# Graph message passing: one product of each batch is made by GpSimd instead of DVE

### What does this kernel compute?

```python
s = xj[:, :64]
v = xj[:, 64:].reshape(e, 32, 3)
m0 = s @ Wm_ss * dist * INV8 + jnp.einsum('eui,ei->eu', v, r_vec) @ Wm_vv * (INV_SQRT3 * INV_SQRT32)
m1 = (s @ Wm_sv)[:, :, None] * r_vec[:, None, :] * INV8 + jnp.einsum('eui,uw->ewi', v, Wm_vs) * dist[:, :, None] * INV_SQRT32
...
agg = jax.ops.segment_sum(msg, row, num_segments=n)
```

### What does the change do?

The product `r_t` leaves DVE's `batch` and is made in GpSimd's stream, for batch q - 2 after the four gathers of batch q. It signals on a semaphore of its own, `s_rt`; the summing on PE waits for it, and so does DVE before it overwrites the batch's attributes.

```diff
-        s_rho = sem("outer_products_ready")
+        s_rho = sem("rows_compared")
+        s_rt = sem("outer_products_ready")
...
+            def outer_products(q, r, at):
+                pool.wait_ge(s_xg[r], at)
+                g.tensor_tensor(r_t[r].rearrange("p j (i w) -> p j i w", i=3), spread(feat[r][:, :, T_AT:T_AT + V], 2, 3),
+                                spread(attr_of[r][:, :, 0:3], 3, V), ALU.mult).then_inc(s_rt, 1)
+
             for r in range(RING):
                 gather(r, r, first=True)
+                if r > 1:
+                    outer_products(r - 2, r - 2, 16 * LANE)
             with pool.Fori(1, BATCHES // RING) as i:
                 for r in range(RING):
                     gather(i * RING + r, r)
+                    outer_products(i * RING + r - 2, (r - 2) % RING, i * 16 * LANE + (0 if r < 2 else 16 * LANE))
+            for r in (RING - 2, RING - 1):
+                outer_products(BATCHES - RING + r, r, BATCHES // RING * 16 * LANE)
...
                     dve.wait_ge(s_xd, q - RING + 1)
                     dve.wait_ge(s_rho, q - RING + 1)
+                    dve.wait_ge(s_rt, q - RING + 1)
...
                     dve.wait_ge(s_grp, 2 * q - 2 * RING + 2)
-                v.tensor_tensor(r_t[r].rearrange("p j (i w) -> p j i w", i=3), spread(f[:, :, T_AT:T_AT + V], 2, 3),
-                                spread(attr_of[r][:, :, 0:3], 3, V), ALU.mult)
                 v.tensor_tensor(hot[r], spread(iota1[:, :], 1, LANE), spread(row_of[r], 2, P), ALU.is_equal).then_inc(s_rho, 1)
...
                 pe.wait_ge(s_xd, q + 1)
+                pe.wait_ge(s_rt, q + 1)
```

### What did one profiled run look like?

The page is one execution under the profiler, slowest core; times in us unless marked ns, Lnnn a source line. Parts: engine busy times, 40 slices in busy tenths (PEclk is TensorE's granted clock), DMA queues, the critical chain, the costliest instruction groups (busy, mean ns, idle before and its releaser), DMA issues.

```text
span 3722.8 us, 83283 instructions
## 1 busy us (share of the span) xinstructions
PE 3095.6 (83%) x18620; PEld 2409.9 (65%) x18620; DVE 3403.0 (91%) x7488; ACT 2150.0 (58%) x7984; POOL 2449.3 (66%) x2242
## 2 busy tenths in 40 slices
PE   5699976767756779998888998899999888999887
PEld 4477743333336667777777777777777777777764
DVE  7688999999965559999999999999999999999988
ACT  4245569999962335555555555555555555555554
POOL 3011147777766777777777777777777777777760
PEclk9977877787778999999999999999999999999998
DMA  3011111111136666666565566656666555655671
GB/s 139 7 44 47 47 38 47 45 47 47 47 114 172 180 176 165 161 160 158 153 161 157 158 157 159 160 155 161 157 159 160 159 159 155 160 157 155 159 140 26
DMA packets 272714, 466.08 MB, mean 125 GB/s; under 512 B 156777, under 2 KB 181821, under 8 KB 272317
## 3 DMA queue, kind: packets, MB, share of 16 engines
q0 software_dynamic: 122496, 419.30, 41.5%
q1 hardware_dynamic: 149949, 44.44, 5.2%
HBM read 414.61 MB, written 48.97 MB: 125 GB/s over the span
## 4 chain that ended last, share of the span: by engine, by line
DVE 28%; issue 27%; PE 27%; DVEq 9%; POOL 6%; DMA 2%; SPq 1%; POOLq 1%; ACT 0%; ACTq 0%
DVEq L1129 6%; PE psum L1475 5%; PE psum L1476 4%; DVE space L1133 4%; DVE space L1195 3%; POOL edge_table L604 3%; DVE space L1208 3%; POOL space L617 3%; PE psum L1478 3%; DVE space L1139 3%; DVE space L1180 2%; DVE space L1151 2%; PE psum L1385 2%; PE psum L1512 2%; DVE space L910 2%
## 5 line engine op out<-in xcount | busy, mean ns | idle before, releaser
L617 POOL DMA_INDIRECT space<-node_table,space x1712 | 1919.2, 1121 | 635.9 <-issue 430.9
L815 ACT ACTIVATE space<-psum,space 128x64 f32<-128x64 f32 x3136 | 706.6, 388 | 965.3 <-PE psum L1512 898.5
L1475 PE MATMUL psum<-space 128*128 128x192 f32 x3424 | 932.1, 355 | 334.5 <-DVE space L1151 334.2
L1475 PEld LDWEIGHTS psum<-space 128*128 128x128 f32 x3424 | 537.8, 197 | 441.1 <-DVE space L1133 359.6
L1476 PE MATMUL psum<-space 128*128 128x160 f32 x3424 | 766.0, 306 | 0.0
L750 ACT ACTIVATE space<-space 128x160 f32<-128x160 f32 x1712 | 602.3, 451 | 272.9 <-DMA space<-node_table,space 230.2
L1478 PE MATMUL psum<-space 128*128 128x96 f32 x3424 | 626.8, 266 | 0.0
L1476 PEld LDWEIGHTS psum<-space 128*128 128x128 f32 x3424 | 625.5, 196 | 0.0
L1478 PEld LDWEIGHTS psum<-space 128*128 128x128 f32 x3424 | 576.9, 196 | 0.0
L604 POOL DMA_INDIRECT edge_table<-xall x404 | 437.4, 1083 | 144.8 <-issue 125.2
L1512 PE MATMUL psum<-space 128*128 128x512 f32 x784 | 410.0, 606 | 0.0
(11 more groups left out here) (241 smaller groups left out, 4946.7 us busy)
## 6 DMA issues: line engine op xcount, KB each, us to landing
space<-node_table,space POOLq DMA_INDIRECT x1712
node_table<-space SPq DMA_DIRECT2D x48, 224.0 KB
edge_table<-space SPq DMA_DIRECT2D x8, 888.0 KB, 19.9
space<-edge_table SPq DMA_DIRECT2D x428, 16.0 KB
edge_table<-xall POOLq DMA_INDIRECT x404, 2.4
space<-in_x_dram SPq DMA_DIRECT2D x49, 80.0 KB, 1.8
xall<-in_x_dram SPq DMA_DIRECT2D x1, 3840.0 KB
out_dram<-space SPq DMA_DIRECT2D x49, 66.2 KB
```

Source lines behind the costliest of these rows:

```text
L617: g.indirect_dma_start(out=feat[r][:, j, :], out_offset=None, in_=nodes, in_offset=bass.IndirectOffsetOnAxis(ap=col_of[r][:, j:j + 1].bitc ...
L815: last = a.activation(prod_ss[h][:, :, n2 * (BANK // S) + k], psum[:, n % SRING, k * S:(k + 1) * S], ACT.Copy, scale=agg0[p][:, at:at + 1])
L1475: t.matmul(to, hot[r][:, j, :], feat[r][:, j, 0:SUMS], start=(n == 0), stop=False, skip_group_check=True)
```

### What were the times without the change?

| | before |
|---|---|
| time, median of 3 runs | 3716.21 us (3708.18 to 3723.03) |
| profiled execution: its time, its span | 3724.59 us, 3722.8 us |
| DVE busy | 3403.0 us, 91% |
| PE busy | 3095.6 us, 83% |
| GpSimd (POOL) busy | 2449.3 us, 66% |
| ScalarE (ACT) busy | 2150.0 us, 58% |
| gathers (L617) on POOL, 1712 | 1919.2 us, from 1093.5 us to 3640.0 us |
| idle time of POOL before the gathers | 635.9 us: issue 430.9, DVE L1125 177.2, PE L1478 27.8 |
| product `r_t` (L1145) on DVE, 428 | 235.3 us |

### What was predicted before the run?

The prediction took GpSimd's stream to bound the changed kernel: 255 us from later batches and 63 us from earlier ones, with nothing from DVE's saving, made 3716 + 318 = 4034 us; it predicted 4030 us, range 3920 to 4150.

### Did it help?

New time over old: 1.0596, so slower.

The kernel with the change takes 3942.07 us (median of 4 runs, 3931.23 to 3948.79) against 3719.62 us before (4 runs on the same chip). The ratio is 1.0596, with a 95% interval of 1.0568 to 1.0624: 222 us slower. The profiled execution took 3944.76 us, with a span of 3943.0 us.

What follows compares the result with a forecast made beforehand.

Steps and rivals of the forecast that it cites:

- GpSimd sets the pace: Gather stage: four gathers of 1.13 us and gaps of 0.30 us take 5.73 of 6.02 us, leaving GpSimd 0.3 us.
- The product's price: GpSimd's stream: the moved 128x384 product takes 0.99 us, estimated from a line through its products of 196 and 6464 elements.
- The later stretch: Some 364 later batches, where DVE fills the time before the change: +0.70 us each, +255 us in all.
- forecast period of 6.72 us: GpSimd's need per later batch after the change: 5.73 us of gathers and gaps plus 0.99 us for the product.
- gathers shortened: GpSimd's gathers: one DVE product less beside them may give back 0.2 us a batch; assumed cancelled by stretch of the new product.
- product stretched: GpSimd's new product may be lengthened by neighbouring DVE products; assumed to cancel the 0.2 us a batch gained on gathers.
- The early stretch: Some 64 earlier batches, where GpSimd already sets the pace at 5.13 us: +0.99 us each, +63 us in all.
- the waits that the change adds hardly count: Added waits for the product: almost no cost, since it comes one and two gathers' turns after its data.
- DVE's saving: DVE's batch: losing a 0.55 us product allows 5.47 us instead of 6.02, worth nothing once DVE waits for GpSimd.

### Why was the prediction right in direction, and which of its terms were off?

The main cause: GpSimd's instruction stream had 0.3 us to spare in a batch of 6.02 us, and the change put a product of 0.93 us into it. Without the product, but with every wait that the change adds, the kernel took 3597 us; with an instruction of 0.87 us that reads nothing in its place, 3857 us; with the real one 3942 us. With the product back on DVE and the waits kept it took 3723.38 us, 1.0001 of the kernel before.

Two things add to the bare length of the product. In the later stretch (the last 364 of 428 batches, 134 us of the loss by the traces) GpSimd's product and DVE's products hold each other up: with the instruction that reads nothing, this stretch cost 49 us. In the early stretch (the first 64 batches, as the prediction divides them, 84 us) TensorE's clock falls while it waits for the product: with spare matmuls that keep it up, this stretch cost 45 us.

- **GpSimd sets the pace, however idle it looks.** The prediction read four gathers of 1.13 us and four gaps of 0.30 us out of a POOL that was 75% busy, and found 5.73 of 6.02 us taken. Right: after the change its instructions and gaps add up to 6.36 of 6.39 us a batch. The gaps of 0.30 us in front of the gathers don't count as busy, and nothing filled them here.
- **The product's price.** Forecast 0.99 us, from GpSimd's products of 196 and 6464 elements; measured 0.84 us in the median, which is close to the shortest of all, and 0.93 us in the mean of the later stretch. The Trainium skill, GPSIMD Engine Reference, section "Elementwise — side-by-side cycle accounting", has 4497 ns for an addition of 2048 elements, 2.2 ns an element; for 384 that makes 0.84 us, an estimate, and the trace of this product agrees with its median of 844 ns.
- **The later stretch: +0.70 us a batch forecast, +0.37 measured** (6.02 to 6.39 us from 2000 to 2800 us). This is the mis-sized term. The product starts without a gap of its own, and the gather behind it has one of 0.16 us instead of 0.30, which is 0.14 us. The gathers fell from 1.133 to 1.093 us, 0.16 us for four. The product was 0.06 us shorter than forecast. Together that is 0.36 us less than the forecast period of 6.72 us, and 0.03 us of the measured period is in none of these terms. So 364 batches cost 134 us and not 255. The prediction had let "gathers shortened", 0.2 us, and "product stretched" cancel. With the product on no engine at all a gather took 1.08 us, 0.2 us a batch less than before; the product's stretch was 0.08 us.
- **The early stretch: +0.99 us a batch forecast, +1.5 measured** over the first 44 batches (65 us), and 84 us over the first 64, not 63. The step that failed is "the waits that the change adds hardly count". They don't count alone: with the product back on DVE they cost nothing. But with the product PE was idle for 4.35 us before every second batch, started it at the lower clock level and took 5.9 us for it, and the gather that needed its buffer waited. Six spare matmuls after each of the first 44 batches kept the clock at 1.00 and the pace at 6.0 us; the kernel then took 3898 us instead of 3942. With the product made one batch behind the gathers instead of two, the pace there was 5.73 us, GpSimd's own, and the kernel took 3865 us. That pace is 0.60 us above the 5.13 of before, and the first 64 batches then cost 32 us. So the forecast of 63 us came near the measured 84 partly by luck: the product's price was too high, and the idle PE with its low clock was left out. The Trainium skill, TensorE: Matmul & The Clock Gate, section "What's actually happening", says that the throttled level is the default and that activity releases it; the trace agrees, with pairs of matmuls of 0.90 us after the idle time and of 0.52 us once PE has worked.
- **DVE's saving.** The prediction had DVE down to 5.47 us a batch, waiting for GpSimd. Its busy time stayed at 6.03 us (5.98 before), since its own products with both operands in SBUF were stretched while GpSimd made one (the comparison of rows 688 to 935 ns, the first product of the batch 552 to 682 ns). With a memset in the place of GpSimd's product, which reads nothing, they went back to 685 and 548 ns, and DVE's busy time to 5.59 us. The kernel took 85 us less than with the product; per batch of the later stretch that is 0.26 us, which is GpSimd's own stream getting shorter (gathers of 1.043 instead of 1.093 us, 0.87 instead of 0.93 us for the instruction between them). The Trainium skill, SBUF — State Buffer, section "Who interferes with whom", says that a DVE instruction with two SBUF inputs contends with a GpSimd instruction that reads SBUF, not with one that only writes it; the trace agrees on both counts, by those numbers.

The errors went opposite ways, 134 for 255 and 84 for 63: together 218 us, and 222 measured, where 318 were forecast. The measured 3942 us is 88 us under the 4030 forecast, near the lower end of the range from 3920 to 4150.

### What carries over to other kernels?

Before moving work to an engine that looks free, add up one period of its own stream, instructions and the gaps in front of them, and compare it with the period of the kernel; here "75% busy" was 95% taken. Moving a product with two SBUF operands from DVE to GpSimd can take less off DVE than its duration, because the two engines' products hold each other up: here DVE's busy time fell by 0.39 us a batch when GpSimd ran an instruction that reads nothing, and rose by 0.05 us when it ran the product. And if the new place makes PE wait longer before its bursts, read the granted clock of that stretch before blaming the waits.

### What did the runs show of the hardware that had not been expected?

- A GpSimd product and DVE products with both operands in SBUF hold each other up: DVE's comparison took 1.36 us instead of 0.68 beside a GpSimd product of 0.84 us, while a GpSimd memset of 0.87 us left it at 685 ns in the mean. Even a DVE cast of four elements took 1229 ns in the mean in the early stretch when the product came one batch behind the gathers, against 157 ns before. From 1150 to 1300 us 25 of the 26 such casts began 0.1 to 0.5 us before the product and all ended 0.04 us after it, so here the instruction that began first was the one held up.
- Gathers on GpSimd are stretched beside DVE's products too. In the kernel before, of the gathers from 2000 to 2800 us, the 130 that overlap DVE's product L1145 by over 0.1 us took 1.40 us in the mean and all others 1.05. Taking all of DVE's large products with both operands in SBUF (L1139, L1145, L1147, L1180, L1184), the 387 gathers that overlap one took 1.20 us in the mean, and each of the 144 that overlap none took 0.95 us at most, close to the shortest gather of the run (0.94). That holds beside the long reductions and beside the product L1195, which reads PSUM.
- Spare matmuls made a kernel faster: 44 us for six after each of 44 batches, with the granted clock of the early stretch going from 0.75 to 1.00. After idle times of about 2.25 us, with the product one batch behind, PE began some batches at the higher level and some at the lower (first pairs of 0.59 and 1.00 us, clock 0.91 over 150 us).
